# Per-head norms in three VectorE steps instead of five, with a reordered schedule, in an eight-core attention and mixture-of-experts layer

## The chip, the cores and the metric

The kernel runs on the 8 cores of one Trainium2 chip, the same program on each core with its own share of the data. The time is the device time of the slowest core, in microseconds (us). Each core has TensorE (matmuls), VectorE (DVE), ScalarE (ACT), GpSimd (POOL) and a queue for transfers (SP). Each engine works through its own list of instructions in order; semaphores hold an instruction back until what it needs is there.

## The reference

Input is x of 2 batches, 1024 tokens, 128 features. Two blocks follow each other.

```python
# block 1: one attention head over 128 features, only the top 8 scores of each row kept
h = layernorm(x)
q, k, v = h @ Wq + bq, h @ Wk + bk, h @ Wv + bv
scores = q @ k.T / sqrt(128)          # causal
attn = softmax(keep_top8(scores))
x = x + attn @ v @ Wo + bo
# block 2: 16 heads of 8 features, then a gated mixture of 4 experts
y = layernorm(x)
h = rms(y, n1_w)
q, k = rms(heads(h @ wq.T), qn_w), rms(heads(h @ wk.T), kn_w)   # a norm of each head's 8 values
v = heads(h @ wv.T)
ao = softmax(causal(q @ k.T / sqrt(8))) @ v @ wo.T              # first 32 features zeroed
y = y + ao
xf = rms(y, n2_w); moe = top-2 gated sum of 4 expert networks of xf
x = x + y + moe
# rms(x, w) = x * rsqrt(mean(x*x) + 1.19e-7) * w
```

The change concerns `rms` of the heads: for each token, 48 sums of 8 squares (16 heads of keys of two tiles, 16 heads of queries) and their inverse roots.

## The kernel before

Four cores share a batch. Each core scores all 1024 tokens of its batch in block 1, in eight tiles of 128 tokens (numbered 0 to 7), because every core needs all keys of block 2; of block 2 it computes its own 256 queries. Tiles are taken in pairs, the groups 0 to 3.

Block 1, for tile n: `scores` (TensorE) , `top` (VectorE, the 8 largest), `choose` (VectorE, marks them), `negm` (GpSimd, minus the largest value), `exp` (ScalarE, waits for `chosen` and for `negm_ready`), `select` (VectorE, waits for `exp`), `turn` (TensorE transposes), `takeT` (ScalarE copy out of PSUM), `av` (TensorE), `rden` and `x1` (VectorE), `stats`. A group then goes through `z`, `zroot` (GpSimd, a power), `zc` (centre and scale), `zT`, `takez`, `v` and `kq` (TensorE), `takekq` (ScalarE: the squares `sq`, then a copy `kq`).

Norms of the heads of group g: `rms.5g` to `rms.5g+4` on VectorE. Step 0 (L875) sums squares into `val`. Step 1 (L879) makes `val/8 + eps`. Then `seed.g` on ScalarE: logarithm (L754) and exponential with -0.5 (L756) give a seed `inv`. Steps 2 to 4 (L883, L885, L887) square the seed, multiply with -0.5 and `val`, and finish one Newton step. `kn` scales keys and queries by `inv` (VectorE for group 0, GpSimd for 1 to 3). `hi`, `r1`, `mid`, `lo`, `more`, `moreh` split numbers into three bfloat16 parts, spread over ScalarE, VectorE and GpSimd. `keyT`, `qT` are transposes; `takeK` (ScalarE) and `takeQ` (VectorE) take them out.

Block 2 attention: `m.n` (TensorE) scores, `mr.n` (VectorE, L911) takes the largest of each row, `most` (GpSimd) writes it back, `qT2` and `takeQ2`, then `s2`, `e2` (exponential on ScalarE, L785), `v2`, `sums`, `back`, `inverse`, `heads`, `aoT`, `proj`. After it come the gate (`logits`, `win`, `weights`) and the experts (`hb`, `act`, `glu`, `down`, `out`).

What sets the order is a list written by hand into the file, `SCHEDULE` (L165): each word is a step and its number; the number behind @ is the PSUM bank that it writes. Every engine runs through the whole list and takes the steps that are its own. So a word moved in the list changes an engine's own order only if it crosses another word of the same engine. TensorE waits, before it writes a bank, for the reader of what lay there before (`bank_free`). `SIDE` (L154) says which engine takes the steps that several could take.

GpSimd sets up constants: `pads` clears parts of the tile for the bfloat16 parts, `lower` clears some small tiles, `values` writes ones, `bias` adds a vector to eight tiles (its second half, `bias.1`, is wanted by `x1.4`).

Of the kernel before, what the change touches and what calls it, by code (L numbers as in the profile page):

```python
# [165 lines left out]
idle.0@7 lower.0 root.0 ln.0 ln.1 agg.0 ln.2 ln.3 agg.1 xn.0 root.1 fold.0@2 idle.1@0 idle.2@1 idle.3@3 xn.1 xT.0@4 xn.2 takefold.0 fold.1@6 takeX.0  # L166
q.0@4 takefold.1 ln.4 ln.5 takeq.0 xn.3 xT.1@6 ln.6 ln.7 takeX.1 scores.0@2 agg.2 scores.1@0 root.2 top.0 q.1@1 choose.0 top.1 vo.0@3 takeq.1 choose.1
negm.0 negm.1 xn.4 scores.2@4 xn.5 takevo.0 xn.6 xT.2@5 exp.0 xn.7 top.2 exp.1 scores.3@3 takeX.2 select.0 negm.2 select.1 choose.2 turn.0@6 turn.1@0
bias.0 takeT.0 q.2@1 top.3 takeT.1 exp.2 choose.3 av.0@5 takeq.2 av.1@2 rden.0 negm.3 select.2 scores.4@6 rden.1 bias.1 x1.0 exp.3 x1.1 stats.0
scores.5@0 stats.1 top.4 pads.0 pads.1 select.3 scores.6@2 z.0 negm.4 choose.4 zroot.0 exp.4 top.5 values.0 turn.2@5 takeT.2 zc.0 turn.3@6 nqk.0  # L170
negm.5 takeT.3 choose.5 av.2@7 exp.5 scores.7@5 top.6 select.4 negm.6 select.5 av.3@0 choose.6 exp.6 vo.1@1 rden.2 rden.3 x1.2 x1.3 zT.0@7 top.7
takevo.1 turn.4@2 takez.0 turn.5@0 takeT.4 stats.2 negm.7 stats.3 pads.2 v.0@7 select.6 takeT.5 pads.3 kq.0@3 takeV.0 z.1 av.4@2 choose.7 zroot.1
takekq.0 exp.7 turn.6@3 zc.1 rden.4 rms.0 zT.1@1 av.5@0 takez.1 rms.1 x1.4 takeT.6 select.7 kq.1@2 seed.0 rden.5 stats.4 x1.5 turn.7@3 rms.2 takekq.1
stats.5 rms.3 z.2 rms.4 av.6@0 zroot.2 kn.0 takeT.7 rms.5 hi.0 zc.2 rms.6 av.7@7 r1.0 seed.1 rden.6 mid.0 rms.7 rms.8 moreh.0 rms.9 x1.6 kn.1 stats.6
zT.2@1 takez.2 rden.7 v.1@6 lo.0 takeV.1 kq.2@2 x1.7 hi.1 more.0 takekq.2 r1.1 keyT.0@3 moreh.1 mid.1 stats.7 keyT.1@2 rms.10 takeK.0 lo.1 v.2@1
rms.11 qT.0@4 z.3 takeV.2 more.1 zroot.3 seed.2 takeQ.0 qT.1@6 takeK.1 keyT.2@5 rms.12 kn.2 rms.13 keyT.3@3 rms.14 takeK.2 zc.3 m.0@0 takeQ.1 takeK.3
zT.3@4 mr.0 hi.2 m.1@5 takez.3 r1.2 m.2@0 moreh.2 mr.1 kq.3@7 mid.2 v.3@2 takekq.3 mr.2 lo.2 m.3@4 takeV.3 rms.15 most.0 m.4@6 more.2 most.1 rms.16
qT2.0@3 mr.3 seed.3 qT.2@2 most.2 takeQ2.0 qT2.1@1 keyT.4@0 takeQ2.1 rms.17 mr.4 takeK.4 keyT.5@1 kn.3 qT2.2@3 rms.18 takeK.5 s2.0@6 rms.19 takeQ.2
m.5@4 e2.0 takeQ2.2 s2.1@0 mr.5 m.6@2 most.3 hi.3 v2.0@7 e2.1 r1.3 s2.2@4 mr.6 mid.3 m.7@0 e2.2 v2.1 lo.3 mr.7 qT2.3@2 m.8@3 takeQ2.3 most.4 moreh.3
m.9@5 more.3 s2.3@1 mr.8 keyT.6@0 e2.3 keyT.7@2 mr.9 takeK.6 qT.3@1 takeQ.3 takeK.7 s2.4@4 v2.2 most.5 v2.3 y.0 e2.4 m.10@0 sums.0 y.1 s2.5@6 mr.10  # L180
e2.5 m.11@4 qT2.4@2 back.0@3 mr.11 takeQ2.4 m.12@0 e2.6 m.13@6 mr.12 s2.6@4 v2.4@2 v2.5 mr.13 e2.7 s2.7@0 m.14@4 v2.6 inverse.0 mr.14 m.15@0 most.6
qT2.5@7 mr.15 v2.7 takeQ2.5 m.16@4 e2.8 heads.0 s2.8@6 mr.16 m.17@0 mr.17 s2.9@4 e2.9 m.18@6 sums.1 m.19@0 mr.18 most.7 qT2.6@2 m.20@3 takeQ2.6 mr.19
s2.10@5 e2.10 back.1@2 v2.8@7 mr.20 s2.11@0 e2.11 v2.9 v2.10 inverse.1 heads.1 s2.12@5 e2.12 s2.13@0 m.21@3 v2.11 mr.21 e2.13 s2.14@5 v2.12 e2.14
s2.15@0 e2.15 s2.16@2 s2.17@5 root.3 v2.13 e2.16 v2.14 v2.15 e2.17 s2.18@3 s2.19@1 v2.16@0 e2.18 aoT.0@6 qT2.7@5 e2.19 s2.20@3 takeQ2.7 v2.17 e2.20
v2.18 y.2 s2.21@1 takeA.0 s2.22@3 sums.2 e2.21 root.4 s2.23@5 v2.19 x2.0 e2.22 v2.20 proj.0@7 e2.23 s2.24@1 s2.25@3 x2.1 e2.24 v2.21 v2.22 v2.23 e2.25
s2.26@6 s2.27@1 x2.2 e2.26 v2.24 sums.3 v2.25 e2.27 s2.28@3 s2.29@5 e2.28 xfT.0@7 v2.26 v2.27 e2.29 v2.28 takeF.0 v2.29 act.0 back.2@2 hb.0@5 hb.1@3
inverse.2 back.3@6 heads.2 hb.2@1 inverse.3 gate.0@2 act.1 heads.3 hb.3@0 act.2 logits.0 logits.1 base.0 aoT.1@6 hb.4@2 logits.2 takeA.1 logits.3
act.3 hb.5@4 logits.4 act.4 silu.0 win.0 hb.6@5 win.1 act.5 proj.1@3 act.6 hb.7@2 win.2 x2.3 hb.8@4 win.3 act.7 x2.4 hb.9@0 silu.1 act.8 root.5
gtanh.0 hb.10@1 act.9 hb.11@7 x2.5 act.10 hb.12@3 weights.0 act.11 hb.13@5 glu.0 act.12 xfT.1@1 hb.14@6 glu.1 takeF.1 down.0@0 weights.1 act.13
# [1188 lines left out]
```

## Time and profile before

| | us |
|---|---|
| median of 3 runs (103.94 to 104.09) | 103.97 |
| the profiled execution | 104.05 |
| its span on the slowest core (3), first to last instruction | 102.3 |
| spans of the eight cores | 101.4 to 102.3 |
| TensorE busy | 94.6 (92%) |
| VectorE busy | 84.9 (83%) |
| ScalarE busy | 70.2 (69%) |
| GpSimd busy | 33.0 (32%) |

The granted clock of TensorE is 1.0 on all cores over the whole span, apart from the last microseconds of some. The busy time of TensorE is modelled from the start of each matmul and overlaps waits, so it says more about where it is used than how near it is to its peak. Times in rows count from the start of the span. A row of the timeline has the start, the time of the row, engine, line, operation, output and inputs, and in brackets how long the engine had been idle and who released it. Two successive short instructions overlap a little in the records; what one instruction takes out of its engine's time is the distance between starts.

### The profile page before, as it was taken

The page shows a single profiled execution, that of the slowest core. Times are in us where ns is not written, and L with a number is a line of the kernel's source. Part 1 is how long each engine was busy: PE and PEld are TensorE (multiplying, and loading weights), DVE is VectorE, ACT ScalarE, POOL GpSimd, SP SyncE. Part 2 cuts the span into 40 slices and gives each one's busy share as a digit, 9 for nine tenths or more (in the row PEclk, how much of TensorE's full clock was granted, in tenths as well). Part 3 has the DMA queues.
Part 4 walks back from the last instruction along what each step waited for, and adds up shares of the span by engine and source line. Part 5 has one row for each costly group of instructions (what it writes and reads, how often), then busy time and mean ns, then how long its engine had stood idle before and what let it go on. Part 6 is the DMA issues. An engine that isn't in the chain of part 4 may idle for free.

```text
span 102.3 us, 3003 instructions; the slowest of 8 cores (101.4 to 102.3 us)
## 1 busy us (share of the span) xinstructions
PE 94.6 (92%) x1122; PEld 72.0 (70%) x1122; DVE 84.9 (83%) x264; ACT 70.2 (69%) x156; POOL 33.0 (32%) x98
## 2 busy tenths in 40 slices
PE   6998999999899988888979999999999999999990
...
DVE  4576999999999999999999989999943532868871
ACT  1324683370998999996699597437789999885450
...
DMA packets 2383, 4.18 MB, mean 41 GB/s; under 512 B 320, under 2 KB 1856, under 8 KB 2368
## 3 DMA queue, kind: packets, MB, share of 16 engines
...
q10 hardware_dynamic: 432, 0.34, 1.3%
q8 instruction: 9, 0.15, 0.6%
q14 instruction: 6, 0.05, 0.1%
...
## 4 chain that ended last, share of the span: by engine, by line
PE 52%; DVE 28%; ACT 9%; issue 7%; DVEq 0%
PE ps L1287 9%; PE ps L1254 9%; PE ps L1223 5%; PE ps L1239 5%; PE ps L1117 5%; PE ps L1155 4%; DVE mx L911 3%; PE ps L1297 3%; DVE repl L839 3%; PE ps L1073 3%; ACT pt L785 3%; DVE psel L847 3%; DVE m L833 2%; DVE tmp L495 2%; DVE qst L545 2%
## 5 line engine op out<-in xcount | busy, mean ns | idle before, releaser
L911 DVE TENSOR_REDUCE mx<-ps 128x1 f32<-128x768 f32 (+3 forms) x22 | 23.9, 1118 | 1.4 <-PE ps L1225 1.3
L785 ACT ACTIVATE pt<-ps 128x512 f32<-128x512 f32 (+3 forms) x30 | 19.3, 684 | 4.2 <-PE ps L1244 3.0
L1223 PE MATMUL ps<-kst,qst 128*128 128x512 bf16 (+1 forms) x48 | 13.2, 346 | 1.4 <-DVE qst L545 0.5
L1254 PE MATMUL ps<-pt,vg 128*32 128x128 f32 (+3 forms) x240 | 11.4, 301 | 0.0
L727 ACT ACTIVATE prob<-ps,negm 128x128 f32<-128x128 f32 (+7 forms) x8 | 5.8, 742 | 6.3 <-DVE repl L839 6.3
L1239 PEld LDWEIGHTS ps<-qst,kst 64*128 64x128 bf16 x240 | 5.4, 94 | 6.0 <-DVE mx L911 2.1
L1155 PE MATMUL ps<-xT,qT 128*128 128x512 f32 (+3 forms) x24 | 9.1, 501 | 0.5 <-ACT qT L714 0.4
L1170 PEld LDWEIGHTS ps<-vo,pselT 128*128 128x128 f32 x72 | 8.6, 191 | 1.0 <-issue 0.6
L1170 PE MATMUL ps<-vo,pselT 128*128 128x129 f32 x72 | 9.2, 277 | 0.0
L652 POOL CAST pad<-mx 128x8 bf16<-128x8 f32 x8 | 2.0, 251 | 21.1 <-DVE mx L911 21.1
L1239 PE MATMUL ps<-qst,kst 64*128 64x64 bf16 (+3 forms) x240 | 8.2, 196 | 0.3
L1225 PE MATMUL ps<-cst,identb 128*128 128x256 bf16 x32 | 8.4, 273 | 0.0
L531 ACT COPY kst<-ps 128x1024 bf16<-128x1024 bf16 x8 | 7.8, 1013 | 0.3 <-PE ps L1201 0.2
L1201 PE MATMUL ps<-identb,pad 128*128 128x128 bf16 x96 | 6.8, 219 | 1.3 <-ACT qst L555 0.5
L1254 PEld LDWEIGHTS ps<-pt,vg 128*32 128x32 f32 x240 | 5.5, 109 | 2.5 <-issue 0.9
L1201 PEld LDWEIGHTS ps<-identb,pad 128*128 128x128 bf16 x96 | 5.5, 97 | 2.2 <-ACT qst L555 0.7
L808 ACT ACTIVATE hid<-ps 128x128 f32<-128x128 f32 x22 | 5.6, 276 | 2.0 <-PE ps L1287 1.7
L833 DVE MAX8 m<-ps 128x8 f32<-128x128 f32 (+7 forms) x8 | 6.1, 759 | 1.0 <-PE ps L1157 1.0
L1223 PEld LDWEIGHTS ps<-kst,qst 128*128 128x128 bf16 x48 | 3.8, 97 | 4.2 <-ACT kst L531 1.1
L1117 PE MATMUL ps<-idle 128*128 128x128 bf16 x48 | 5.5, 312 | 1.0 <-DVE idle L813 1.0
L555 ACT COPY qst<-ps 64x256 bf16<-64x256 bf16 x12 | 4.4, 365 | 2.6 <-PE ps L1209 2.5
L1287 PE MATMUL ps<-xfT,w 128*128 128x128 f32 x36 | 6.0, 283 | 0.0
...
## 6 DMA issues: line engine op xcount, KB each, us to landing
...
```

Of the source, the lines that this page charges most:

```text
L785: nc.scalar.activation(pt[:, n % NPT, :, :, 0:wdt], two("s2", n, 2 * CH).rearrange("p (a n q) -> p a n q", a=2, n=4)[:, :, :, 0:wdt], ACT. ...
L833: v.max(m8[:, n, :], two("scores", n, P * (n + 1))).then_inc(topped, 1)
L911: v.tensor_reduce(mx[:, g, p:p + np_], two("m", n, np_ * keys).rearrange("p (n k) -> p n k", n=np_), AX_X, ALU.max, negate=True).then_inc( ...
L1117: mm(bank_of(what, n)[:, 0:P], idle[:], idle[:], start=True, stop=True)
L1155: last = mm(bank[:, 0:wdt], qT[:, n * P:(n + 1) * P], xT[:, k0:k0 + wdt], start=True, stop=not diag)
L1170: last = mm(bank_of(what, n)[:, 0:D + 1], pselT[:, n % 2, kb * P:(kb + 1) * P], vo[:, kb, :], start=(kb == 0), stop=(kb == n))
L1201: last = nc.tensor.transpose(bb[:, p * P:(p + 1) * P], pad[:, g, AT[i] + 2 * SLOT * p:AT[i] + 2 * SLOT * (p + 1)], identb[:])
L1223: last = mm(both[:, at:at + wdt], ql, kst[:, p + i, k0:k0 + wdt], start=True, stop=not diag)
L1225: last = mm(both[:, at + wdt - 2 * P:at + wdt], identb[:], mask_q, start=False, stop=True)
L1239: last = mm(banks[:, a, i, 0:half], kst[rr, p, kb * P:(kb + 1) * P], ql, start=(i == 0), stop=not diag, skip_group_check=True)
L1254: last = mm(bank[32 * i:32 * i + 32, :, at:at + half], vg[:, kb, 4 * quad + i, :], pt[:, n % NPT, :, i, 0:half], start=first, stop=final)
L1287: last = mm(bank_of(what, n)[:, 0:P], wt, rr, start=(q == 0), stop=(q == nr - 1))
```

## The change

- The tile of squares gets a ninth column for each of the 48 sums. GpSimd fills it once with 8 times epsilon (in `lower`, a new semaphore `margin_ready` tells VectorE). The sum over nine then is the sum of squares plus 8 eps, and step 1 (L879) goes away; the division by 8 goes into the logarithm's scale.
- The seed's square (L883) moves to ScalarE as a third instruction of `seed`. VectorE has three steps for each group: the sum, the product with -0.5/8 and `val`, the Newton step.
- `scr` gets a slice for each group.
- `SCHEDULE` loses eight words and is reordered in many places, mostly by a few words, and most banks are named anew.

```diff
-RMS = 5
+RMS = 3
-        sq = sb("sq", [P, 2, 3 * P])
+        sq = sb("sq", [P, 2, 3 * H, HD + 1])
-        scr = sb("scr", [P, NV])
+        scr = sb("scr", [P, NG, NV])
                 elif what == "lower":
                     pool.memset(gl[:, :, 1], 0.0).then_inc(logits_clear, 1)
+                    pool.memset(sq[:, :, :, HD], HD * RMS_EPS).then_inc(margin_ready, 1)
-                    nc.scalar.activation(sq[:, n % 2, :], b[:, 0:3 * P], ACT.Square)
+                    nc.scalar.activation(sq[:, n % 2, :, 0:HD], heads3(b[:, 0:3 * P]), ACT.Square)
                 elif what == "seed":
-                    act.wait_ge(rms_step, RMS * n + 2)
-                    nc.scalar.activation(logs[:, n], val[:, n], ACT.Ln).then_inc(seed_step, 1)
-                    act.wait_ge(seed_step, n + 1)
-                    nc.scalar.activation(inv[:, n], logs[:, n], ACT.Exp, scale=-0.5).then_inc(seed_ready, 1)
+                    act.wait_ge(rms_step, RMS * n + 1)
+                    nc.scalar.activation(logs[:, n], val[:, n], ACT.Ln, scale=1.0 / HD).then_inc(seed_step, 1)
+                    act.wait_ge(seed_step, 2 * n + 1)
+                    nc.scalar.activation(inv[:, n], logs[:, n], ACT.Exp, scale=-0.5).then_inc(seed_step, 1)
+                    act.wait_ge(seed_step, 2 * n + 2)
+                    nc.scalar.activation(scr[:, n], inv[:, n], ACT.Square).then_inc(seed_ready, 1)
                     if i == 0:
                         dve.wait_ge(kq_ready, g + 1)
-                        ins = v.tensor_reduce(val[:, g], heads3(sq[:, g % 2, :]), AX_X, ALU.add)
+                        dve.wait_ge(margin_ready, 1)
+                        ins = v.tensor_reduce(val[:, g], sq[:, g % 2], AX_X, ALU.add)
                     if i == 1:
-                        ins = v.tensor_scalar(val[:, g], val[:, g], 1.0 / HD, RMS_EPS, ALU.mult, ALU.add)
-                    if i == 2:
                         dve.wait_ge(seed_ready, g + 1)
-                        ins = v.tensor_tensor(scr[:], inv[:, g], inv[:, g], ALU.mult)
-                    if i == 3:
-                        ins = v.scalar_tensor_tensor(out=scr[:], in0=scr[:], scalar=-0.5, in1=val[:, g], op0=ALU.mult, op1=ALU.mult)
-                    if i == 4:
-                        ins = v.scalar_tensor_tensor(out=inv[:, g], in0=scr[:], scalar=1.5, in1=inv[:, g], op0=ALU.add, op1=ALU.mult)
+                        ins = v.scalar_tensor_tensor(out=scr[:, g], in0=scr[:, g], scalar=-0.5 / HD, in1=val[:, g], op0=ALU.mult, op1=ALU.mult)
+                    if i == 2:
+                        ins = v.scalar_tensor_tensor(out=inv[:, g], in0=scr[:, g], scalar=1.5, in1=inv[:, g], op0=ALU.add, op1=ALU.mult)
```

The order that each engine gets, in the stretches that the prediction speaks of (steps that others take are left out):

```
GpSimd before: lower.0 root.0-2 negm.0-2 bias.0 negm.3 bias.1 pads.0 pads.1 negm.4 zroot.0 values.0 nqk.0 negm.5 negm.6 negm.7 pads.2 pads.3 zroot.1
GpSimd after:  pads.0 root.0-2 negm.0-2 bias.0 negm.3 negm.4 negm.5 lower.0 pads.1 values.0 zroot.0 pads.2 bias.1 negm.6 negm.7 zroot.1 nqk.0

VectorE before: top.6 select.4 select.5 choose.6 rden.2 rden.3 x1.2 x1.3 top.7 stats.2 stats.3 select.6 z.1 choose.7
VectorE after:  select.4 rden.2 top.6 rden.3 x1.2 x1.3 zc.0 choose.6 stats.2 stats.3 select.5 select.6 top.7 z.1 choose.7

VectorE before: r1.1 moreh.1 stats.7 rms.10 rms.11 z.3 more.1 takeQ.0 rms.12 rms.13 rms.14 zc.3 takeQ.1 mr.0
VectorE after:  r1.1 stats.7 moreh.1 z.3 rms.6 more.1 takeQ.0 rms.7 takeQ.1 rms.8 zc.3 mr.0

ScalarE before: exp.6 takevo.1 takez.0 takeT.4 takeT.5 takeV.0 takekq.0 exp.7 takez.1 takeT.6 seed.0 takekq.1 takeT.7 hi.0 seed.1 mid.0
ScalarE after:  exp.6 takez.0 takeT.4 takevo.1 takeT.5 takekq.0 takeV.0 exp.7 takez.1 takeT.6 seed.0 takekq.1 takeT.7 hi.0 seed.1 moreh.0 mid.0

ScalarE before: moreh.2 mid.2 takekq.3 takeV.3 seed.3 takeQ2.0 takeQ2.1 takeK.4 takeK.5 e2.0
ScalarE after:  mid.2 moreh.2 takekq.3 takeQ2.0 takeV.3 seed.3 takeQ2.1 takeK.4 takeK.5 e2.0

VectorE before: takeQ.3 y.0 sums.0 y.1 mr.10              after: takeQ.3 sums.0 y.0 y.1 mr.10
VectorE before: sums.3 inverse.2 heads.2 inverse.3 heads.3 logits.0   after: sums.3 logits.0-3 inverse.2 logits.4 inverse.3 heads.2 heads.3
TensorE before: hb.2 gate.0 hb.3 aoT.1 hb.4               after: gate.0 hb.0 hb.1 back.3 hb.2 hb.3 hb.4 aoT.1
```

## Rows read from the trace of the kernel before

**Rows 1.** The page, busy tenths of each engine in 40 slices of 2.56 us.
```profile
PE   6998999999899988888979999999999999999990
DVE  4576999999999999999999989999943532868871
ACT  1324683370998999996699597437789999885450
```
**Rows 2.** Busy us from 28 to 45: length, PE, PEld, DVE, ACT, POOL; clock, DMA.
```profile
28.00:45.00 17.00, 15.96 (x159) 14.72 (x157) 16.45 (x57) 15.77 (x34) 8.92 (x22) 1.00 0.02 5
```
**Rows 3.** Instructions grouped by form, VectorE, 28 to 56 us: busy us, mean ns, idle.
```profile
L875 DVE TENSOR_REDUCE val<-sq 128x48 f32<-128x384 f32 x4 | 2.2, 540 | 0.0
L879 DVE TENSOR_SCALAR val<-val 128x48 f32<-128x48 f32 x4 | 1.3, 317 | 0.1
L883 DVE TENSOR_TENSOR scr<-inv 128x48 f32<-128x48 f32 x4 | 0.8, 202 | 0.1
```
**Rows 4.** Timeline of ScalarE: squares, `hi.0`, the seed of groups 1 and 3.
```profile
33.22 0.49 ACT L750 ACTIVATE sq<-ps 128x384 f32<-128x384 f32 x1 [0.27 <-PE ps L1185]
...
35.01 0.51 ACT L760 CAST pad<-kq 128x384 bf16<-128x384 f32 x1
35.70 0.24 ACT L754 ACTIVATE logs<-val 128x48 f32<-128x48 f32 x1 [0.18 <-DVE val L879]
35.98 0.24 ACT L756 ACTIVATE inv<-logs 128x48 f32<-128x48 f32 x1
...
50.15 0.24 ACT L754 ACTIVATE logs<-val 128x48 f32<-128x48 f32 x1 [0.77 <-DVE val L879]
```
**Rows 5.** Timeline of VectorE: `r1.0`, `r1.1`, L879 of groups 1 and 2, `mr.0`.
```profile
35.35 0.32 DVE L879 TENSOR_SCALAR val<-val 128x48 f32<-128x48 f32 x1
35.59 0.55 DVE L514 TENSOR_TENSOR kq<-kq,pad 128x384 f32<-128x384 f32 x1
...
39.13 0.56 DVE L514 TENSOR_TENSOR kq<-kq,pad 128x384 f32<-128x384 f32 x1
...
40.77 0.58 DVE L879 TENSOR_SCALAR val<-val 128x48 f32<-128x48 f32 x1
...
45.36 1.23 DVE L911 TENSOR_REDUCE mx<-ps 128x4 f32<-128x1024 f32 x1
```
**Rows 6.** Timeline of GpSimd: root.0, bias.1, pads.1, zroot.0, values.0, negm.6.
```profile
4.94 0.19 POOL L585 TENSOR_SCALAR sm<-mv 128x2 f32<-128x2 f32 x1 [2.35 <-DVE mv L827]
...
15.43 1.59 POOL L666 TENSOR_TENSOR xq<-xq,bvo 128x512 f32<-128x512 f32 x1
...
17.49 0.46 POOL L619 MEMSET pad<- 128x112 f32 x3
...
18.72 0.19 POOL L639 TENSOR_SCALAR zr<-mv 128x2 f32<-128x2 f32 x1 [0.19 <-DVE mv L866]
...
19.66 0.95 POOL L624 MEMSET vg<- 128x1024 f32 x1
...
22.81 1.56 POOL L644 TENSOR_SCALAR negm<-m 128x1 f32<-128x1 f32 x1 [1.69 <-DVE m L833]
```
**Rows 7.** Timeline of VectorE (select.4 and .5) and of ScalarE (exp.6).
```profile
22.64 1.67 DVE L847 SCALAR_TENSOR_TENSOR psel<-repl,prob 128x640 f32<-128x640 f32 x2
...
25.42 1.01 ACT L727 ACTIVATE prob<-ps,negm 128x896 f32<-128x896 f32 x1 [2.76 <-DVE repl L839]
```
**Rows 8.** Chain of work that ended last: seed.3, e2.0, statistics of y.0, s2.5.
```profile
50.15 0.25 ACT logs L754
...
53.91 1.04 ACT pt L785
...
61.24 0.49 DVE so L918 x2
...
62.24 0.34 PE ps L1239 x8
```
**Rows 9.** Timeline: the last part of heads.3 on VectorE, aoT.1 on TensorE.
```profile
87.42 0.29 DVE L944 TENSOR_TENSOR ao<-ps,rec 128x32 f32<-128x32 f32 x2
...
87.77 0.33 PE L1073 MATMUL ps<-ident,ao 128*128 128x128 f32 x1
```

More of the change, by code:

```diff
@@ L165 @@
 SCHEDULE = """
[L166 to L189, printed above, removed]
@@ L194 @@
-out.4 down.5@5 down.6@4 out.5 down.7@0 out.6 out.7
+idle.0@0 pads.0 root.0 ln.0 ln.1 agg.0 ln.2 ln.3 fold.0@4 idle.1@1 idle.2@2 idle.3@3 agg.1 xn.0 root.1 takefold.0 xn.1 xT.0@2 xn.2 fold.1@4 takeX.0
+takeq.0 q.0@3 xn.3 xT.1@7 ln.4 ln.5 ln.6 takeX.1 ln.7 scores.0@2 takefold.1 agg.2 scores.1@0 top.0 root.2 q.1@1 top.1 vo.0@6 choose.0 takeq.1 choose.1
+negm.0 xn.4 scores.2@4 negm.1 xn.5 exp.0 xn.6 exp.1 scores.3@5 xn.7 takevo.0 top.2 select.0 xT.2@3 negm.2 select.1 top.3 takeX.2 bias.0 turn.0@6
+turn.1@0 takeT.0 choose.2 q.2@2 takeT.1 exp.2 choose.3 av.0@1 takeq.2 av.1@0 select.2 negm.3 rden.0 rden.1 scores.4@6 x1.0 exp.3 x1.1 stats.0 select.3
@@ new lines @@
+turn.2@5 scores.5@0 top.4 stats.1 negm.4 choose.4 exp.4 scores.6@3 top.5 takeT.2 z.0 negm.5 choose.5 turn.3@2 lower.0 takeT.3 av.2@5 pads.1 select.4
+exp.5 values.0 av.3@7 rden.2 top.6 vo.1@2 zroot.0 rden.3 x1.2 turn.4@0 pads.2 x1.3 zc.0 bias.1 choose.6 zT.0@5 scores.7@6 negm.6 exp.6 stats.2 stats.3
+select.5 takez.0 select.6 takeT.4 turn.5@4 takevo.1 v.0@0 top.7 takeT.5 kq.0@3 av.4@2 z.1 takekq.0 negm.7 choose.7 zroot.1 takeV.0 turn.6@3 nqk.0
+exp.7 zc.1 rden.4 rms.0 zT.1@5 av.5@0 takez.1 x1.4 select.7 takeT.6 kq.1@2 seed.0 rden.5 stats.4 turn.7@3 x1.5 takekq.1 rms.1 stats.5 rms.2 z.2 av.6@6
```

27 lines of the change are left out of this document (22 added, 5 removed).

## The prediction, made before the changed kernel ran

> **What bounds the kernel now.** I read the busy tenths first [rows 1]: TensorE is nearly full from 38 us to the end, VectorE from about 10 to 65 us, ScalarE full in the slices from 28 to 50 us. So no single engine bounds the middle. The busy time of the stretch from 28 to 45 us says the same in numbers [rows 2]: VectorE 16.45 of 17.0 us, ScalarE 15.77. The chain of waits runs over VectorE up to 50.15 us, then over ScalarE (seed, copies, first exponential at 53.91) and from 56 us over TensorE with short detours [rows 8]. The reading that matters: what starts TensorE's dense part (the first `e2`, at 53.91) earlier moves the end by as much, because TensorE then has hardly any idle time left to absorb it; and until then a microsecond taken from VectorE counts only where ScalarE and TensorE are not late as well.
>
> **Part 1, the two removed VectorE steps.** The scale-and-epsilon step has a mean of 317 ns and the seed's square 202 ns, four of each: 2.08 us of records [rows 3]. Successive records overlap by about 0.08 us (35.35 + 0.32 is 0.08 past the next start of 35.59, [rows 5]), so eight instructions give back 2.08 - 8 x 0.08 = 1.44 us. It is uneven: L879 costs 0.24 us in group 1 (35.35 to 35.59) and 0.58 - 0.08 = 0.50 in group 2 [rows 5].
>
> **Part 2, the ninth column.** The sum over 384 elements takes 540 ns [rows 3]; over 432 it is at most in proportion, 540 x 48/384 = 0.07 us more, at least nothing; I take 0.05, four times: 0.2 us. The squares written with a gap after each eight are not in the trace; the nearest row is the same activation without a gap, 0.49 us [rows 4]; I take no change, and as bound a doubling on one of four, 0.5 us.
>
> **Part 3, the square on ScalarE.** The seed's two instructions start 0.28 us apart, each waiting for the one before (35.70 and 35.98, [rows 4]); a third adds 0.27, four times 1.08 us, on an engine that is full from 28 to 45 us. Two of the waits that it fills were there for VectorE's removed step: 0.18 us before group 1's logarithm [rows 4]. For the chain sum, seed, Newton step: minus L879 (0.24), minus L883 (0.20), plus 0.27 on ScalarE: 0.17 us shorter. Each group:
> - Group 0: the seed comes behind a queue of ScalarE copies. Its square ends 0.27 us later than the seed ended before, and VectorE, which would be there sooner, waits. I take a gain of 0.1.
> - Group 1: the step after the sum waits for `hi.0`, which ends at 35.01 + 0.51 on ScalarE, so the time saved by L879 becomes a wait; `x1.6` starts 0.2 us earlier. Then `av.7` (TensorE) and `zT.2`, `takez.2`, `hi.1` behind it set when `r1.1` starts, 39.13 [rows 5]. Gain at 39.13: nothing. TensorE and ScalarE are late as well there; they are the cover that eats groups 0 and 1.
> - Group 2: here VectorE is alone. From `r1.1` to `mr.0` it is 45.36 - 39.13 = 6.23 us [rows 5]. The new list has neither L879 (0.50) nor L883 (0.20), and the sum is 0.05 longer. It also puts `takeQ.0` and `takeQ.1` between the steps of the norm: a short step that doesn't wait for the one ahead of it costs 0.20 - 0.08 = 0.12 us instead of 0.24, so twice 0.12 less. 6.23 - 0.50 - 0.20 - 0.24 + 0.05 = 5.34 us. ScalarE's seed is ready about 0.1 us later than VectorE wants it. I take 0.8 us gained. `m.0` and `takeK.1` are there by then.
> - Group 3: VectorE saves 0.2 us by start distance; ScalarE's `seed.3` no longer leads the chain at 50.15 [rows 8], as two copies are put ahead of it into its wait of 0.77 us [rows 4]; it keeps step with VectorE.
>
> **Part 4, the order from 18 to 31 us.** VectorE does the same work in another order; tracing it through with the start distances of the trace gives the same time up to `choose.6`. GpSimd doesn't. `bias.1` went from 15.43 us (1.59 us long) to behind `zroot.0` and `pads.2`, and `negm.6` now stands behind it [rows 6]. By the same tracing `top.5` ends near 20.1, then `negm.5` and `lower` with 0.8 together (an estimate), two `pads` with 0.6 each (17.49 + 0.46 and two short fills), `values` 0.9, `zroot.0` 0.94 (18.72 to 19.66), `bias.1` 1.3 to 1.6 [rows 6]: 20.1 + 5.3 = 25.4, `negm.6` starts at about 25.5. `exp.6` waits for it: 25.75 instead of 25.42 [rows 7]. Behind `exp.6` on ScalarE are queued takez.0, takeT.4, takevo.1, takeT.5, takekq.0, and `exp.7` now waits for takeV.0 also: 0.2 us late when the norms begin. I take plus 0.2; bounds 0 and 1.1 (the rival below). What is moved at no cost: `pads.0` (0.6 us) to the front of GpSimd, which there waits 2.35 us for the first statistics [rows 6] (without that cover it would delay `root.0` by 0.6); `lower` with the new fill, wanted at 30.5 us and done by 21; no transfer is moved and SP's list is as before; the copies from the folds on ScalarE stand in waits of over 0.4 us.
>
> **Part 5, the dense part.** `s2.5` waits for `sums.0`, which stands behind two statistics of 0.49 us [rows 8]; they are swapped, and TensorE starts `s2.5` at 62.24, right behind `sums.0`; `m.11`, which doesn't wait for it, now comes first: minus 0.1. `aoT.1` waited for `heads.3` (87.42 + 0.29, start 87.77, [rows 9]); TensorE now has `hb.4` before it, which starts 0.2 us sooner: minus 0.15, with plus 0.3 as bound, because four `logits` steps now stand before `heads.3`. The rest of the order of the experts changes the place of work in a full queue: nothing, bounds plus and minus 0.2.
>
> **The sum**, at the start of the dense part: + 0.2 (part 4) - 0.8 (group 2) + 0.1 (what ScalarE is late in group 3) = - 0.5; then - 0.25: - 0.75 us. The profiled execution took 104.05 us, 102.3 of span and 1.75 around it: 103.30. The median of the runs shown is 0.08 below the profiled one: **103.2 us**.
>
> **Rivals.**
> - *The port.* `negm.6` took 1.56 us instead of 0.19, exactly while two `select` steps ran (22.81 to 24.37 against 22.64 to 24.24) [rows 6, 7]. In the new order it comes at 25.5 by my count, and `select.5` starts at 25.7. If GpSimd comes 0.2 us later than I think, `negm.6` stands still for 0.8 us more, `exp.6` starts at 26.6, `select.6` and the ScalarE queue behind it are 1.1 us late instead of 0.2. Sum: - 0.75 + 0.9 = + 0.15, so 104.1; from a `negm.6` after 25.7 us on. For it: the margin is smaller than my error. Against: 0.2 us of margin all the same. Chance 0.25.
> - By the Trainium skill ("SBUF — State Buffer", section "Who interferes with whom"), a VectorE instruction with two SBUF inputs and a GpSimd instruction that reads SBUF exclude each other for a whole instruction, whoever comes first. By that rule, the trace agrees (1.56 us against 0.19), and the rival's price would be the whole of `select.5`.
> - *ScalarE becomes the bound*, the slower side. If every one of the four squares lies on the path between 28 and 50 us, it is + 1.08, less 0.4 for the waits on L879 that it can fill (0.18 in group 1, a part of 0.77 in group 3), with nothing of VectorE's gain: 103.97 + 0.7 = 104.6. It decides if ScalarE is still without idle time before 45 us and VectorE starts to wait for `seed`. For it: 15.77 of 17.0 us busy. Against: ScalarE has waits of its own in front of two of the four seeds [rows 4]. Chance 0.12.
> - *VectorE alone bounds* until 56 us: then 1.44 - 0.2 = 1.24 us, 0.5 for short steps that no longer stand next to each other, and 0.25 behind it: 2.0 us, 102.0. Chance 0.08; it needs `r1.1` to start sooner than 39.13 by 0.5 us.
> - *Gains are covered*: `mr.0` starts 0.6 us sooner, but the copies of ScalarE before `e2.0` do not: 103.8. Chance 0.12.
>
> **How the numbers follow.** Forecast 103.2 with chance 0.43; its own range from the bounds is 102.8 to 103.6. The rivals take 0.25, 0.12, 0.08 and 0.12. About 0.2% (0.2 us) is what a measurement of this kernel can tell from no change. Faster: 0.43 + 0.08 + half of the covered case (0.06) + 0.03 of the port case = 0.60. Slower: 0.12 + 0.08 of the port case = 0.20. Same: 0.06 + 0.14 = 0.20. Range: 102.5 to 104.4, which leaves out the far ends of two rivals.
>
> **What would show it.** VectorE 256 instructions for 264 and busy 1.5 to 1.9 us less, ScalarE 160 for 156. `r1.1` at 39.1 to 39.4; `mr.0` near 44.75; `e2.0` near 53.4; `negm.6` with 0.19 us at 25.5, `exp.6` at 25.75. L875 at 0.59 us. No idle TensorE before `aoT.1`. Wrong if `negm.6` is long, if ScalarE waits nowhere and VectorE stands before L885, or if TensorE has new idle time after 56 us.

## The result, and the profile after

| | before | after |
|---|---|---|
| median of the runs made side by side, us | 104.01 | 104.68 |
| ratio to before | | 1.0064 (95% interval 1.0048 to 1.0081) |
| the profiled execution, its span (slowest core), us | 104.05, 102.3 | 104.66, 102.9 |
| instructions of VectorE, ScalarE, GpSimd | 264, 156, 98 | 256, 160, 99 |

The change makes the kernel 0.64% slower: 104.68 us, where 103.2 was forecast. One of the six executions after the change took 115.15 us, with a granted clock of 0.82 to 0.83 on two cores; such slow ones are left out of all ratios. The page of the changed kernel, busy time of each engine and the busy tenths:

```profile
PE 94.2 (92%) x1122; PEld 72.3 (70%) x1122; DVE 84.3 (82%) x256; ACT 70.2 (68%) x160; POOL 31.7 (31%) x99
...
PE   6998989996899999599997998999999999999991
DVE  4764998999999989999999999999944523678971
ACT  1324654450689998998999686537589999877530
```

The eight steps are gone from VectorE (264 to 256), but its busy time falls by 0.6 us only (84.9 to 84.3), not by the 1.5 to 1.9 us expected. Something else on VectorE got longer. Grouped by form, 28 to 58 us (as [rows 3]: busy us, mean ns | idle), the norms are not it:

```profile
L880 DVE TENSOR_REDUCE val<-sq 128x48 f32<-128x432 f32 x4 | 2.3, 585 | 0.0
```

The sum over nine takes 585 ns for 540. The timeline shows what is long. VectorE before, then VectorE after and GpSimd after (start, us, what):

```profile
20.20 0.59 DVE L495 TENSOR_SCALAR tmp<-xs,mv,zr 128x128 f32<-128x128 f32 x2
20.70 0.08 DVE L839 MATCH_VALUE_LOAD repl<-m,ps 128x8 f32 x1
```
```profile
24.01 1.56 DVE L496 TENSOR_SCALAR tmp<-xs,mv,zr 128x128 f32<-128x128 f32 x2
25.49 0.08 DVE L843 MATCH_VALUE_LOAD repl<-m,ps 128x8 f32 x1
25.57 1.08 DVE L843 MATCH_REPLACE8 repl<-m,ps 128x896 f32<-128x896 f32 x1
...
24.12 0.15 POOL L622 MEMSET pad<- 128x64 bf16 x1
24.23 1.26 POOL L668 TENSOR_TENSOR xq<-xq,bvo 128x512 f32<-128x512 f32 x1
25.57 0.19 POOL L646 TENSOR_SCALAR negm<-m 128x1 f32<-128x1 f32 x1
...
26.68 1.01 ACT L729 ACTIVATE prob<-ps,negm 128x896 f32<-128x896 f32 x1 [3.90 <-DVE repl L843]
```

`zc.0`, two short instructions, takes 1.56 us for 0.59, and is over when GpSimd's `bias.1` (24.23 + 1.26 = 25.49) is over. `choose.6` starts behind it, and `exp.6` on ScalarE waits for `choose.6` (3.90 us idle, released by VectorE), not for `negm.6`, which takes its normal 0.19 us at 25.57. `exp.6` starts at 26.68 for 25.42 before [rows 7]. All eight cores show a `zc.0` of 1.5 to 1.6 us where `bias.1` meets it.

**How far each kernel is late.** The time before the first scores varies by a few tenths from execution to execution. So I count from the end of `scores.0` on TensorE and take, for a step, the median over the eight cores of its end, minus the same for the kernel before. All of that is from one profiled execution of each kernel. Three kernels were profiled twice: the two figures for the last output differ by 0.01 us at most. In us, plus is later; `s2.1` is the second unit of TensorE's dense part, `v2.8` its middle, `out.7` the last output:

| kernel | top.4 | choose.6 | r1.1 | mr.0 | s2.1 | v2.8 | out.7 | time, before beside it | ratio (95%) |
|---|---|---|---|---|---|---|---|---|---|
| after | +0.65 | +1.30 | +1.49 | +0.92 | +0.45 | +0.21 | +0.68 | 104.68, 104.01 | 1.0064 (1.0048 to 1.0081) |
| 1 bias.1 back | +0.65 | +0.34 | +0.52 | -0.05 | -0.52 | -0.76 | -0.29 | 103.71, 103.93 | 0.9977 (0.9966 to 0.9988) |
| 2 norms alone | 0 | 0 | -0.13 | -0.24 | -0.26 | -0.26 | -0.27 | 103.73, 103.93 | 0.9977 (0.9964 to 0.9991) |
| 3 order alone | +0.65 | +1.40 | +2.04 | +1.88 | +1.23 | +1.42 | +1.88 | 105.67, 103.93 | 1.0171 (1.0152 to 1.0191) |
| 4 before, bias.1 late | 0 | +1.19 | +1.20 | +1.19 | +1.20 | +1.19 | +1.18 | 105.06, 103.93 | 1.0104 (1.0087 to 1.012) |
| 5 after, a quarter of bias.1 | +0.65 | +0.50 | +0.69 | +0.12 | -0.34 | -0.57 | -0.10 | 104.00, 104.04 | 1.0019 (0.9983 to 1.0055) |
| 6 column alone | 0 | 0 | -0.13 | 0 | -0.12 | -0.13 | -0.10 | 103.97, 104.12 | 0.9987 (0.9955 to 1.0019) |
| 7 square alone | 0 | 0 | +0.04 | -0.24 | +0.04 | +0.04 | +0.04 | 104.22, 104.04 | 1.0039 (1.0005 to 1.0073) |
| 8 xT.2 first | +1.48 | +0.95 | +1.14 | +0.56 | +0.10 | -0.14 | +0.33 | 104.36, 104.12 | 1.0014 (0.9984 to 1.0044) |
| 9 new to select.2 | +0.65 | +0.65 | +0.52 | +0.41 | +0.39 | +0.39 | +0.38 | 104.50, 104.17 | 1.0031 (0.9986 to 1.0076) |
| 10 new to takeT.3 | +0.65 | +2.22 | +2.09 | +1.98 | +1.97 | +1.96 | +1.95 | 107.46, 104.17 | 1.0306 (1.0231 to 1.0382) |
| 11 old to rms.0 | 0 | 0 | +0.53 | -0.05 | -0.51 | -0.75 | -0.29 | 103.75, 104.12 | 0.9959 (0.9923 to 0.9994) |
| 12 as 11, again | 0 | 0 | +0.53 | -0.04 | -0.51 | -0.75 | -0.28 | 103.78, 104.04 | 0.9982 (0.9937 to 1.0026) |
| 13 as 11, old from v2.3 | 0 | 0 | +0.53 | -0.05 | -0.51 | -0.34 | -0.35 | 103.78, 104.12 | 0.9996 (0.9958 to 1.0034) |
| 14 as 11, copies first | 0 | 0 | +0.53 | +0.26 | -0.21 | -0.45 | +0.02 | 104.08, 104.04 | 1.0001 (0.9972 to 1.0031) |
| 15 old to rms.5 | 0 | 0 | +0.73 | +0.40 | -0.07 | -0.31 | +0.16 | 104.29, 104.17 | 1.0007 (0.9956 to 1.0057) |
| 16 old to r1.1 | 0 | 0 | -0.13 | -0.40 | -0.87 | -1.12 | -0.65 | 103.43, 104.17 | 0.9894 (0.9831 to 0.9956) |
| 17 as 16, again | 0 | 0 | -0.13 | -0.40 | -0.87 | -1.11 | -0.64 | 103.46, 104.06 | 0.9922 (0.9888 to 0.9957) |
| 18 after, again | +0.65 | +1.30 | +1.49 | +0.92 | +0.45 | +0.21 | +0.68 | 104.78, 104.06 | 1.0086 (1.0044 to 1.0128) |

Read along a row, a difference between two columns is what the stretch between them gains or loses.

### The profile page after: what moved, and what is told of

It is laid out like the page before. It is cut to its first block, busy times and chain, and to the rows that moved or that the text cites. A ratio compares the mean times of both kernels' runs of the same rounds, so it can differ in the third digit from the quotient of the medians.

```text
span 102.9 us, 3004 instructions; the slowest of 8 cores (101.8 to 102.9 us)
## 1 busy us (share of the span) xinstructions
PE 94.2 (92%) x1122; PEld 72.3 (70%) x1122; DVE 84.3 (82%) x256; ACT 70.2 (68%) x160; POOL 31.7 (31%) x99
## 4 chain that ended last, share of the span: by engine, by line
PE 50%; DVE 12%; POOL 4%; issue 4%; ACT 3%; DVEq 0%; POOLq 0%; ACTq 0%
PE ps L1255 9%; PE ps L1288 9%; PE ps L1224 8%; PE ps L1240 5%; PE ps L1298 3%; DVE qst L546 3%; PE ps L1202 3%; PE ps L1226 2%; DVE mx L912 2%; PE ps L1074 2%; PE ps L1210 2%; PE ps L1164 2%; POOL tmp L496 1%; PE ps L1186 1%; PE ps L1171 1%
## 5 line engine op out<-in xcount | busy, mean ns | idle before, releaser
L1202 PE MATMUL ps<-identb,pad 128*128 128x128 bf16 x96 | 6.3, 219 | 1.1 <-POOL pad L521 1.1
L1156 PEld LDWEIGHTS ps<-xT,qT 128*128 128x128 f32 x24 | 3.9, 190 | 3.2 <-issue 2.8
```

Of the source, the lines that this page charges most:

```text
L1156: last = mm(bank[:, 0:wdt], qT[:, n * P:(n + 1) * P], xT[:, k0:k0 + wdt], start=True, stop=not diag)
L1202: last = nc.tensor.transpose(bb[:, p * P:(p + 1) * P], pad[:, g, AT[i] + 2 * SLOT * p:AT[i] + 2 * SLOT * (p + 1)], identb[:])
```

## The experiments

**1. The changed kernel with bias.1 back in its old place.** My theory after the result: the 1 us at the port is the loss (the port: what VectorE and GpSimd shut each other out of in the prediction's first rival). The rivals: the new order loses it elsewhere, or ScalarE with its squares does.

```diff
-... pads.2 x1.3 zc.0 bias.1 choose.6 ...
+... select.2 negm.3 bias.1 rden.0 rden.1 ...
```

> The changed kernel with one word moved: bias.1 back to its old place on GpSimd, behind negm.3. Theory 1 (GpSimd's bias.1, 1.26 us long, blocks the second tensor_scalar of zc.0 on VectorE): zc.0 takes 0.6 us instead of 1.56, choose.6 and exp.6 come about 1 us sooner, and the time falls by 0.5 to 1.0 us, to 103.7 to 104.2. Theory 2 (the squares on ScalarE set the middle): zc.0 is short, but the time stays within 0.2 us of 104.7. Theory 3 (the order of the dense part loses it): the same as theory 2, and the loss stands behind 85 us.

Measured: 103.71 us, 0.23% faster than before; 0.97 us less than after in the last column of the table (+0.68 to -0.29), and 0.96 at `choose.6`. VectorE and GpSimd of this kernel:

```profile
23.68 0.59 DVE L495 TENSOR_SCALAR tmp<-xs,mv,zr 128x128 f32<-128x128 f32 x2
...
23.35 0.45 POOL L619 MEMSET pad<- 128x112 f32 x3
23.74 0.13 POOL L620 MEMSET pad<- 128x16 f32 x1
```

`zc.0` has its 0.59 us again. GpSimd's short fills run beside it and are over at 23.95 us, before its first instruction would end; they cost it nothing here. A long fill does, in kernels 4 and 10.

**2 to 4. The parts of the change, one by one.** Kernel 2 has the three-step norms in the old order; kernel 3 the new order with five steps; kernel 4 is the kernel before with `bias.1` moved:

```diff
-... negm.3 select.2 scores.4@6 rden.1 bias.1 x1.0 ...
+... negm.4 choose.4 zroot.0 bias.1 exp.4 ...
```

> The old order and old banks, with the words of the two removed steps taken out: three-step norms, ninth column, square on ScalarE and nothing else. Theory 1: faster than before by 0.3 to 0.8 us, 103.2 to 103.7, since zc.0 is not under bias.1. Theory 2: slower than before, 104.5 or more, with VectorE waiting ahead of L886 for the seed. Theory 3: as theory 1.

> The new order and new banks with the old five steps: each scale-and-epsilon step stands right behind its sum, each square right ahead of its product. Theory 1: zc.0 takes 1.5 us and the time is 104.9 to 105.5, more than the changed kernel by what the norms save. Theory 2: at most 104.2, as ScalarE has no squares. Theory 3: about as the changed kernel, 104.7.

> The kernel before with one word moved: bias.1 behind zroot.0 on GpSimd, so that it starts when zc.0 does (about 19.5 us). Theory 1: the second tensor_scalar of zc.0 stands still for 0.7 to 1.0 us, zc.0 takes 1.3 to 1.6 us instead of 0.59, and the time rises by 0.5 to 1.0 us to 104.5 to 105.0. Theories 2 and 3: no change, 103.8 to 104.2.

Measured: kernel 4 is 1.0% slower, by this one word; that is 0.06 us more than expected. `zc.0` takes 1.79 us, the same 1.2 us are there at every later step of the table, and nothing of it is made good:

```profile
20.19 1.79 DVE L494 TENSOR_SCALAR tmp<-xs,mv,zr 128x128 f32<-128x128 f32 x2
...
19.68 1.27 POOL L665 TENSOR_TENSOR xq<-xq,bvo 128x512 f32<-128x512 f32 x1
20.88 0.95 POOL L623 MEMSET vg<- 128x1024 f32 x1
```

The 1.2 us are not all `bias.1`'s. It is over at 20.95, and `zc.0` at 21.98, 0.15 us behind the end of the fill `values.0` (20.88 + 0.95 = 21.83), which the moved word has pushed there. Before the change that fill ran from 19.66 to 20.61 [rows 6] and `zc.0` lost nothing. Where only `bias.1` is in the way (kernel 3, rows further down), `zc.0` ends 0.36 us behind it; from that I estimate 0.5 us for `bias.1` and 0.7 for the fill. So this kernel shows that a GpSimd step moved beside `zc.0` costs its time to the end, but not what `bias.1` alone costs; kernels 1 and 5 show that.

The order alone (kernel 3) is 1.7% slower, 105.67 us, 0.17 more than expected; its `zc.0` takes 1.66 us. The norms alone are worth 0.27 us in the old order. In the new order they are worth much more: kernel 3 to the changed kernel is +1.88 to +0.68, 1.20 us (0.10 of it at `zc.0`). So the new order needs the short norms.

**5. The dose.** The changed kernel with its own order, and a `bias.1` of a quarter of the size; it leaves out the bias on three of four tiles.

```diff
+                    k = 4 if n == 0 else 1
-                    four = xq[:, 4 * n + 2:4 * n + 6, :]
+                    four = xq[:, 4 * n + 2:4 * n + 2 + k, :]
```

> The changed kernel with its own order, bias.1 in its late place, but bias.1 adds to one of its four tiles only (part of x is left without the bias; the output is not the reference's). Nothing of the order differs from the changed kernel. Port theory: what zc.0 loses is the length of the GpSimd instruction that it meets, so with a bias.1 of 0.3 to 0.5 us instead of 1.26 zc.0 takes 0.6 to 0.85 us instead of 1.56, choose.6 comes 0.7 to 0.95 us sooner and the time is 103.7 to 103.9. Order theory (the late place of zc.0 or of other steps costs the time, bias.1 is a bystander): 104.5 to 104.7, as the changed kernel.

```profile
23.85 0.76 DVE L496 TENSOR_SCALAR tmp<-xs,mv,zr 128x128 f32<-128x128 f32 x2
...
24.07 0.46 POOL L669 TENSOR_TENSOR xq<-xq,bvo 128x128 f32<-128x128 f32 x1
```

`bias.1` is 0.80 us shorter (1.26 to 0.46) and so is `zc.0` (1.56 to 0.76), with no word of the order changed. `choose.6` gains 0.80, the end 0.78; the time of 104.00 is 0.1 us above the expected span. The port theory stands, the order theory falls.

**6 and 7. Each half of the norms alone**, in the old order with four steps: the ninth column (L879 goes), or the square on ScalarE (L883 goes).

> The kernel before with the ninth column and without L879, the seed's square still on VectorE, old order. Theory P (in group 2 L879 was long because GpSimd's lo.1 held the port, and without it the copies of more.1 stand there instead): from the start of more.1's first copy to the end of its second are 0.9 us instead of 0.45, and the time falls by 0 to 0.2 us, 103.7 to 103.9. Rival (what is taken off VectorE is gained): L879's 0.24 + 0.50 us come back in full, 103.2 to 103.4.

> The kernel before, with the seed's square (L883) moved to ScalarE and nothing else; four norm steps on VectorE, L879 stays. Theory P (the bound of the stretch is shared, a short VectorE step gives 0.2 us at most): 0 to 0.2 us faster than before, each of the four seeds 0.27 to 0.45 us longer on ScalarE. Theory 2 (ScalarE is the bound, every square lies on the path): 104.3 or more.

Neither half gives much: 0.10 us and -0.04 us by the table; the column's time of 103.97 us is 0.07 above the expected span, and the square's time of 104.22 us lies between its two theories (its ratio, 1.0005 to 1.0073, is if anything slower, where 0 to 0.2 us faster was expected), and no square of the four shows as a loss of its own length. The column, VectorE and GpSimd in group 2:

```profile
40.59 0.60 DVE L877 TENSOR_REDUCE val<-sq 128x48 f32<-128x432 f32 x1
...
41.27 0.54 DVE L900 COPY pad<-pad 128x256 bf16<-128x256 bf16 x1
41.72 0.43 DVE L901 COPY pad<-pad 128x128 bf16<-128x128 bf16 x1
42.22 0.86 DVE L545 COPY qst<-ps 64x512 bf16<-64x512 bf16 x2
...
41.05 0.68 POOL L519 TENSOR_TENSOR pad<-kq,pad 128x256 bf16<-128x256 f32 x1 [2.32 <-ACT pad L764]
41.68 0.43 POOL L520 TENSOR_TENSOR pad<-kq,pad 128x128 bf16<-128x128 f32 x1
```

L879 was 0.58 us long in group 2 [rows 5] and 0.17 to 0.32 us elsewhere. It was long beside GpSimd's `lo.1` (1.05 us); before the change it ended at 41.35, right behind the first of `lo.1`'s two instructions (40.64 + 0.67 = 41.31). Without it, the next instruction of the same kind meets `lo.1`: the copies of `more.1` take 0.89 us (41.27 to 42.15), for 0.45 before. The stall moves, and `takeQ.0` starts no sooner (0.00 at its end against before). With the square on ScalarE `mr.0` starts 0.24 us sooner, but `s2.1`, behind ScalarE's work, is 0.04 late; only both halves together bring it 0.26 sooner.

**8 to 10. The rest of the new head.** With `bias.1` back, `choose.6` is still 0.34 us late and `choose.7` 0.49. In the new list `xT.2` stands behind `scores.3` on TensorE, and `top.3` ahead of `choose.2` on VectorE. Kernel 8 is kernel 1 with

```diff
-... exp.1 scores.3@5 xn.7 takevo.0 top.2 select.0 xT.2@3 ...
+... exp.1 xT.2@3 scores.3@5 xn.7 takevo.0 top.2 select.0 ...
```

Kernels 9 and 10 have the new order up to `select.2` and up to `takeT.3`, and the old one behind it, with three-step norms and `bias.1` in its old place.

> The run with bias.1 moved back, with one more word: xT.2 ahead of scores.3 on TensorE again. Theory A1 (the lateness of the head comes from scores.4, which waits for takeq.2 behind xT.2): top.4 starts 0.6 to 0.8 us sooner from agg.2, choose.6 about 0.4 sooner, 103.2 to 103.4 us. Theory A2 (it comes from elsewhere in the head): top.4 is sooner, choose.6 is not, and the time stays at 103.6 to 103.8.

> Three-step norms, new order only up to select.2, old order (and bias.1 in its old place) from there. If the late top.4 comes from the words ahead of select.2 (takeX.2 and q.2 behind scores.3, takeq.2 late, scores.4 late), top.4 ends 0.6 to 0.9 us late counted from agg.2 as in the changed kernel, choose.6 0.5 us late, and the time is 0.3 to 0.6 us above that of the kernel with the norms alone (103.73): 104.0 to 104.3. If it comes from later words, top.4 and choose.6 are where they were and the time is 103.7.

> Three-step norms, new order up to takeT.3, old order from there. By the same account choose.6 is 0.5 us late if the loss lies ahead of select.2 or between select.2 and takeT.3 and is not made good; if the words between (select.3, turn.2, negm.4, stats.1) make it good, choose.6 is at most 0.2 us late. Time 103.7 to 104.3; equal to the run before it if the middle words are neutral.

Kernel 8 missed on the side it was aimed at: `xT.2` and `q.2` came back to their old times, but `scores.3` now came later, `choose.2` stood behind `top.3`, which waits for it, `exp.2` was late, and `top.4` behind `select.3` came 0.83 us later than without the move. The two moves belong together. Kernel 9 shows the place: `top.4` is 0.65 late from the words ahead of `select.2`. Its 104.50 us are 0.2 above the expected span. It has the norms that give kernel 2 its -0.27, so at the end the new head costs 0.65 us here (+0.38 to -0.27), all of it. TensorE before, and in kernel 9:

```profile
12.11 0.61 PE L1073 MATMUL ps<-ident,tmp 128*128 128x128 f32 x4
...
13.81 1.02 PE L1139 MATMUL ps<-xT,wqk 128*128 128x512 f32 x2
```
```profile
12.90 0.61 PE L1074 MATMUL ps<-ident,tmp 128*128 128x128 f32 x4
13.34 0.49 PE L1164 MATMUL ps<-xq,psel 128*128 128x128 f32 x3
14.18 1.13 PE L1140 MATMUL ps<-xT,wqk 128*128 128x512 f32 x2 [0.35 <-ACT xT L710]
```

`xT.2` (12.11, now 12.90) ends late, `q.2` waits 0.35 us for the copy of it, `scores.4` waits for `q.2`. Kernel 10 was meant to be neutral and is 3% slower; it is the mix that is at fault: `zroot.0` stands behind the late `lower.0` and `pads.1` on GpSimd, `zc.0` in its early place waits for it, and VectorE stands still with all that is behind:

```profile
22.60 1.01 DVE L496 TENSOR_SCALAR tmp<-xs,mv,zr 128x128 f32<-128x128 f32 x2 [1.48 <-POOL zr L643]
...
22.52 0.95 POOL L625 MEMSET vg<- 128x1024 f32 x1
```

Here `zc.0` has no `bias.1` beside it, but the fill `values.0`, which started 0.08 us ahead: it takes 1.01 us for 0.59 and ends at 23.61, 0.14 behind the fill.

**11 to 13. The old head with the new rest**: old order up to `rms.0`, new order behind it. Kernel 13 has the old order again from `v2.3` on.

> The three-step norms with the old order up to the first norm (rms.0) and the new order behind it. Theory A (the new order of block 1 costs 0.5 us even without the blocked zc.0: its choose.6 ended 0.5 us later than before, measured from agg.2): 103.1 to 103.3 us. Theory B (that lateness is hidden by TensorE and ScalarE further on, so the head's order is worth nothing): 103.6 to 103.8, as the run with bias.1 moved back.

> The mix once more: old order up to the first sum, new order behind it, three-step norms. If the first result holds, 103.5 to 103.8 us and 0.2 to 0.5 us faster than before; if the new order behind the head is worth nothing, as the kernel with the norms alone (0.23% faster).

> As the run before, with the old order also from the second row-value product (v2.3) to the end; so only the stretch from rms.0 to v2.3 is new. Theory A (the new order of the dense part gains nothing or loses 0.15 us): equal to the run before or 0.1 to 0.2 us faster, 103.0 to 103.2. Rival (the prediction's gain of 0.25 us for the swapped sums.0 and the filled place ahead of aoT.1 is real): 0.2 to 0.3 us slower than the run before.

103.75 and 103.78 us: the new rest is worth something, but `r1.1` is 0.53 late in this mix. That comes from the seam: the new words name bank 5 for `zT.1`, where the old head has put `scores.7`, so `zT.1` waits until `exp.7` has read them and starts 0.37 us later behind the start of `exp.7` than in kernel 2:

```profile
30.89 0.44 PE L1074 MATMUL ps<-ident,tmp 128*128 128x128 f32 x2 [0.20 <-ACT prob L729]
```

Kernel 13 is not told apart from before by its time. By the table the old tail ends at -0.35, the new one at -0.29: the new order of the dense part gains 0.24 up to `v2.8` and loses 0.46 behind it, so it is worth nothing.

**14. Copies first.** If VectorE's copies start together with `lo.1`, who gets the port?

```diff
-... z.3 rms.6 takeK.0 qT.0@5 lo.1 more.1 seed.2 ...
+... z.3 takeK.0 qT.0@5 lo.1 more.1 rms.6 seed.2 ...
```

> The mix with VectorE's two bf16 copies more.1 put ahead of the sum of group 2, so that they start together with GpSimd's lo.1 and not 0.4 us into it. Lock theory (the two engines shut each other out, who is there first goes first): either the copies take 0.46 us instead of 0.74 and lo.1 ends 0.3 to 0.5 us later, or, if lo.1 is first, the copies take about 1.1 us and the sum is late by that; seed.2 starts 0.3 us (first case) or 1 us (second case) later. Time: first case within 0.2 us of the mix, second case 0.3 to 0.8 us slower. If the copies are long for another reason (their own shape), they take 0.74 again and lo.1 is where it was.

```profile
40.78 0.23 DVE L901 COPY pad<-pad 128x256 bf16<-128x256 bf16 x1
40.93 0.66 DVE L902 COPY pad<-pad 128x128 bf16<-128x128 bf16 x1
41.51 0.59 DVE L880 TENSOR_REDUCE val<-sq 128x48 f32<-128x432 f32 x1
...
40.83 0.71 POOL L520 TENSOR_TENSOR pad<-kq,pad 128x256 bf16<-128x256 f32 x1 [1.92 <-ACT pad L767]
41.50 0.42 POOL L521 TENSOR_TENSOR pad<-kq,pad 128x128 bf16<-128x128 f32 x1
```

Neither case as I wrote it. The first copy, 0.05 us ahead of `lo.1`, goes through (0.23 us); then GpSimd has the port, and the second copy (0.18 us when alone) ends with GpSimd's first instruction (41.59 and 41.54). So here the port changed hands between two instructions of a step. The sum is late, and the time is 0.3 us above that of kernel 12 on the same chip.

**15 to 18. Where to cut.**

> Three-step norms, old order up to the Newton step of group 1, new order behind it. As the run with the cut at r1.1 if nothing between matters: 103.2 to 103.5, 0.4 to 0.8 us faster than before; zT.1 without its wait of 0.35 us for a bank. If the mix's 0.5 us is all there is, 103.6 to 103.8.

> Three-step norms, old order up to r1.1, new order behind it. If what the new order gains lies from r1.1 on (short steps put between takeQ.0 and takeQ.1), mr.0 starts 0.5 us sooner than before and e2.0 0.8 to 0.9, end 0.5 to 0.8 us sooner: 103.2 to 103.5. If the gain needed the new order of 30 to 39 us, 103.7.

> The mix with the cut at r1.1 again, on one chip with the changed kernel. If its trace is right (last output 0.9 us sooner than before), 103.1 to 103.4 us, ratio to before 0.990 to 0.994. If the first figure was the chip's luck, 0.996 to 0.998 as for the kernel with the norms alone.

> The changed kernel again on the same chip: 104.5 to 104.8 us, ratio to before 1.005 to 1.008, so 1.2 to 1.7 us above the mix, if what separates the two is the 1 us at the port and the 0.6 us of the new head.

The cut at `rms.5` makes `r1.1` 0.73 late and gives nothing (missed). It is a seam again: up to `r1.1` its list differs from that of kernel 16 only in bank names and in `x1.7`, which stands ahead of `lo.0`. The new words put `zT.2` into bank 7, where the old head has `av.7`, so TensorE waits for `x1.7` to read it, 0.65 us:

```profile
38.43 0.44 PE L1074 MATMUL ps<-ident,tmp 128*128 128x128 f32 x2 [0.65 <-DVE xs L862]
```

The cut at `r1.1` has `mr.0` 0.40 us sooner and `s2.1` 0.87, near what was expected (the second time, 103.46 us, is 0.06 above the expected span), and is the best kernel of the study: 103.43 and 103.46 us, ratio 0.9922 (0.9888 to 0.9957), 1.3 us faster than the changed kernel on the same chip (104.78). Its order up to `r1.1` is the old one, with the norms' words dropped, and the new one behind that.

## Why the prediction was wrong, step by step

- **Part 4, "tracing it through ... gives the same time up to choose.6": this step failed.** I gave `zc.0` the start distance that it had at 20.20 us, beside nothing of GpSimd but the fill `values.0`, which cost it nothing there. In its new place `bias.1` runs, and it costs 0.96 us (kernel 1 against after). I had put `bias.1` at its right time: `negm.6` behind it was forecast at 25.5 and came at 25.57 on the slowest core. I followed GpSimd's list to ask when `negm.6` gets its turn, and not what `bias.1` runs beside. A further 0.34 us at `choose.6` come from the rest of the order: 0.65 from the words ahead of `select.2` (kernel 9), which I hadn't traced at all, since they are ahead of the stretch, less 0.31 that the new order behind them makes good (kernel 1, +0.65 at `top.4` to +0.34). Forecast there +0.2, measured +1.30.
- **The rival of the port** had the right mechanism and about the right price (0.9 and 0.96 us), with the two engines exchanged: it let VectorE's `select.5` hold up GpSimd's `negm.6`, and GpSimd held up VectorE. Its time of 104.1 was too low, as it still counted on the gains of the norms. The sentence of the Trainium skill that I cited ("SBUF — State Buffer", section "Who interferes with whom") speaks of both directions, and the same section names tensor_scalar and copy among the operations that can take the shared ports. By that rule, kernel 5 agrees: 0.80 us less on one engine, 0.80 on the other.
- **Part 1, 1.44 us given back:** the durations were right, but a duration under contention was counted as work. In the old order the norms give 0.27 us at the end, in the new one 1.20 us, against 1.24 of sum (1.44 less 0.2). So the first term of the rival "VectorE alone bounds" came nearly true, in an order that pays for it elsewhere; its time of 102.0 did not.
- **Part 2:** forecast +0.05 us for each sum, measured +0.045. The squares with the gap take 0.49 us, as before. Held.
- **Part 3, ScalarE:** the third instruction costs 0.27 us, as said (42.62, 42.92, 43.19 in the rows below). Four of them on ScalarE do not make it the bound (kernel 7: +0.04 us); that rival fell.

```profile
42.62 0.26 ACT L756 ACTIVATE logs<-val 128x48 f32<-128x48 f32 x1
42.92 0.24 ACT L758 ACTIVATE inv<-logs 128x48 f32<-128x48 f32 x1
43.19 0.24 ACT L760 ACTIVATE scr<-inv 128x48 f32<-128x48 f32 x1
```

- **Part 3, group 2, 0.8 us gained:** mis-sized. From `r1.1` to `mr.0` the changed kernel gains 0.57 us (1.49 to 0.92), with an `r1.1` that is late; with an `r1.1` in time 0.27 (kernel 16), with the norms alone 0.11. Two terms were too large. Of L879's 0.50 us, 0.26 was the wait for `lo.1` (group 1 has 0.24 without it), and that came back: the two copies take 0.74 us from 42.27 for 0.45 before. And the short steps between `takeQ.0` and `takeQ.1` gave nothing for 0.24: L886 still costs 0.24 (43.81 to 44.05), and the last step had cost only 0.13 before too (43.18 to 43.31), as `zc.3` behind it doesn't wait for it. Against these, about 0.1 us was gained that I hadn't put in: the sum frees VectorE after 0.49 us (41.78 to 42.27), where L879, which waited for it, started 0.58 after it before (40.19 to 40.77). VectorE of the changed kernel:

```profile
41.78 0.57 DVE L880 TENSOR_REDUCE val<-sq 128x48 f32<-128x432 f32 x1
42.27 0.39 DVE L901 COPY pad<-pad 128x256 bf16<-128x256 bf16 x1
42.58 0.43 DVE L902 COPY pad<-pad 128x128 bf16<-128x128 bf16 x1
42.93 0.85 DVE L546 COPY qst<-ps 64x512 bf16<-64x512 bf16 x2
43.81 0.21 DVE L886 SCALAR_TENSOR_TENSOR scr<-scr,val 128x48 f32<-128x48 f32 x1
```

- **Part 3, group 3, "keeps step":** forecast 0.1 us lost between `mr.0` and the dense part, measured 0.46 to 0.47 us gained in every kernel with the new order and the short norms there (0.92 to 0.45, -0.05 to -0.52, -0.40 to -0.87), and 0.02 with the norms alone. The likely cause is `takeQ2.0`, two copies of 0.75 us together, which now stands in the wait of 0.77 us ahead of `seed.3` [rows 4] and no longer in ScalarE's queue between the seed and `e2.0`; in the changed kernel ScalarE has no wait there. No run moves this step alone. I named the move and gave it no price.

```profile
49.93 0.75 ACT L556 COPY qst<-ps 64x256 bf16<-64x256 bf16 x2
...
51.02 0.26 ACT L756 ACTIVATE logs<-val 128x48 f32<-128x48 f32 x1
```

- **Groups 0 and 1:** forecast nothing at `r1.1`. Norms alone: 0.13 us sooner. Near enough.
- **Part 5, -0.25 us:** measured +0.23 from `s2.1` to the end in the changed kernel (0.45 to 0.68), and next to nothing against the old tail (kernel 13). `s2.5` came no sooner by the swap, since `m.11` goes ahead of it; `aoT.1`, now behind `hb.4` and the `logits`, lost about 0.5 us against `back.2` where 0.15 of gain and 0.3 of loss as bound had been put.
- **The sum:** at the start of the dense part forecast -0.5, measured +0.45. Of the 0.95 between, part 4 is 1.10 (+1.30 for +0.2; 0.96 of it the port), the way from `choose.6` to `r1.1` 0.19, group 2 0.23, and group 3 gave 0.57 back: 1.10 + 0.19 + 0.23 - 0.57 = 0.95. Part 5 adds 0.48, which makes +0.68 of -0.75 at the end.

The late `r1.1` of the mixes cut at `rms.0` and `rms.5` (0.53 and 0.73 us) belongs to the mixes, not to the change: a bank named by the new order that the old head still holds. Against kernel 2 it makes 0.37 us of 0.66 in the first (the rest is open) and nearly all in the second, where `zT.2` starts 0.81 us later. Left open is which word ahead of `select.2` makes the 0.65 us: `xT.2` behind `scores.3` accounts for the wait of `q.2`, but moving it alone (kernel 8) made `top.4` later.
